# Query-weight rounding in two halves, an earlier diagonal, and four weight roundings moved behind the transition's first copies

### Which function is being tuned?

```python
def ffn(x):                          # x: tokens x 512
    q = x @ Wq                       # 4 heads, 2 halves of 64
    q1, q2 = halves(q)
    s1, i1 = top_k(q1 @ keys1.T, 8)  # 128 keys a half
    s2, i2 = top_k(q2 @ keys2.T, 8)
    scores, idx = top_k(s1 + s2, 8)  # over the 64 pairs, of 4,096 experts
    hidden = silu(x @ e_down[idx].T) * relu(scores)
    return hidden @ e_up[idx]

def branch(u):
    state = butterfly(u @ W_b_rank @ W_b_state)
    return state @ W_c_rank @ W_c_model + D_vec * u

x = x + 0.5 * ffn(layernorm(x))
x = x + branch(layernorm(x))
x = x + 0.5 * ffn(layernorm(x))
```

### What does the change do?

Three things change, and a fourth small order. The rounding and the remainder of the first half of the query weights are made in two halves of 128 columns, one for each pair of heads that the first queries take; between the halves stands the second tile of x, and TensorE waits for each half where it uses it. The diagonal is made in up step 26. Of the four weight roundings that stood at the end of the up steps, two (blocks 2 and 3) move behind the transition's first two copies. In VectorE's order the second x remainder of stage 1 stands ahead of the third tile's statistics.

```diff
+LATE = 4
+DIAG_AT = 26
...
             def query_weights_low(j):
 
-                pool.wait_ge(qk_high, j + 1)
+                pool.wait_ge(qk_high, j)
...
+            def first_weights_high(h):
+
+                act.wait_ge(qk_in[0], 16)
+                cols = slice(h * P, h * P + P)
+                act.copy(wq[:, H, 0, :, cols], wq_raw[:, 0, :, cols]).then_inc(first_high, 1)
...
+            def diagonal():
+                act.wait_ge(att_in, 16 * 5)
+                for block in range(SPARE_BLOCKS - DVE_STEP, SPARE_BLOCKS):
+                    act.wait_ge(*hidden_low_done(0, block))
+                for c in range(KC):
+                    ins = act.activation(diag[:, c, :], ident[:], ACT.Copy, scale=dcol[:, c:c + 1])
+                ins.then_inc(diag_done, 1)
...
             x_rounded(0, 0)
-            query_weights_high(0)
+            first_weights_high(0)
             x_rounded(0, 1)
+            first_weights_high(1)
             query_weights_high(1)
...
-                    if u < STEPS - TAIL and (n := s * ITEMS + STEPS + u + NW) < STAGES * ITEMS:
+                    if s == 0 and u == DIAG_AT:
+                        diagonal()
+                    if u < STEPS - LATE and (n := s * ITEMS + STEPS + u + NW) < STAGES * ITEMS:
                         weights_high(n)
...
-                act.wait_ge(att_in, 16 * 5)
-                for block in range(SPARE_BLOCKS - DVE_STEP, SPARE_BLOCKS):
-                    act.wait_ge(*hidden_low_done(0, block))
-                for c in range(KC):
-                    ins = act.activation(diag[:, c, :], ident[:], ACT.Copy, scale=dcol[:, c:c + 1])
-                ins.then_inc(diag_done, 1)
                 for t in range(NT - 1):
                     branch_x(t)
                     branch_z(t)
+                    if t == 0:
+                        for i in range(NW - LATE, NW - TAIL):
+                            weights_high((s + 1) * ITEMS + i)
...
-            def query_weights_low():
-
-                dve.wait_ge(qk_high, 1)
-                parts = wq[:, :, 0, :, :]
-                dve.tensor_tensor(parts[:, L, :, :], wq_raw[:, 0, :, :], parts[:, H, :, :].bitcast(F32), ALU.subtract).then_inc(first_low, 1)
+            def first_weights_low(h):
+
+                dve.wait_ge(first_high, h + 1)
+                cols = slice(h * P, h * P + P)
+                dve.tensor_tensor(wq[:, L, 0, :, cols], wq_raw[:, 0, :, cols], wq[:, H, 0, :, cols].bitcast(F32),
+                                  ALU.subtract).then_inc(first_low, 1)
...
             x_remainder(0, 0)
-            query_weights_low()
+            first_weights_low(0)
             x_remainder(0, 1)
+            first_weights_low(1)
...
                 x_remainder(1, 0)
+                x_remainder(1, 1)
                 statistics(1, "ffn", 2)
-                x_remainder(1, 1)
...
             def queries(s, pair, h2, heads=(0, 1)):
 
                 pe.wait_ge(x_low, s * NT + 2 * pair + 2)
-                if s == 0:
-                    pe.wait_ge(qk_low, 1) if h2 else pe.wait_ge(first_low, 1)
+                if s == 0 and h2:
+                    pe.wait_ge(qk_low, 1)
                 for h in heads:
+                    if s == 0 and h2 == 0:
+                        pe.wait_ge(first_low, h + 1)
```

More of the change, by code:

```diff
@@ L194, in build_program @@
         qk_low = sem("qk_low")
+        first_high = sem("first_high")
         first_low = sem("first_low")
```

### What did one profiled run look like?

How to read it: one execution, slowest core, us unless ns; L and a number is a source line. 1 busy time by engine, 2 the same in 40 slices (tenths; PEclk the granted TensorE clock), 3 DMA queues, 4 the chain that set the end, 5 groups by cost and what they waited for, 6 DMA issues and landing times.

```text
span 418.8 us, 8569 instructions; the slowest of 8 cores (413.9 to 418.8 us)
## 1 busy us (share of the span) xinstructions
PE 381.8 (91%) x2173; PEld 340.7 (81%) x2173; DVE 336.4 (80%) x843; ACT 227.7 (54%) x573; POOL 232.8 (56%) x242
## 2 busy tenths in 40 slices
PE   6798998989979899998989989999999999989886
PEld 6798988999979676776766989999999887767765
DVE  3679997865469999999866689977654798999995
ACT  2323567685746566566432314777776565655651
POOL 2676654996866788988411100105141358888962
PEclk9898999999999999999989999999999999999999
DMA  6605881865436445556540223737553532644542
GB/s 175 169 1 173 247 280 40 261 212 177 129 116 179 146 152 160 168 179 185 165 147 0 82 72 109 258 100 236 175 161 112 190 116 78 183 129 126 162 138 100
DMA packets 30064, 62.67 MB, mean 150 GB/s; under 512 B 9682, under 2 KB 10322, under 8 KB 30016
## 3 DMA queue, kind: packets, MB, share of 16 engines
q1 hardware_dynamic: 20512, 54.05, 40.9%
q0 software_dynamic: 9504, 8.08, 7.3%
HBM read 79.21 MB, written 9.44 MB: 212 GB/s over the span
## 4 chain that ended last, share of the span: by engine, by line
PE 40%; DVE 23%; issue 17%; ACT 8%; DMA 5%; POOL 5%; DVEq 1%; ACTq 0%; POOLq 0%; SPq 0%
PE B L1008 22%; PE O L1008 6%; PE O L1056 6%; DVE w L885 4%; DVE B L855 4%; DMA rows<-experts,idx 4%; DVE rows L839 4%; ACT w L510 3%; ACT hot L548 2%; PE O L1143 1%; DVE i L722 1%; DVE hid L862 1%; DMA raw<-weights 1%; PE O L1121 1%; DVE v L713 1%
## 5 line engine op out<-in xcount | busy, mean ns | idle before, releaser
L1008 PE MATMUL O<-w,hs 128*128 128x512 f32 x576 | 137.6, 394 | 11.3 <-DVE hs L868 8.0
L1008 PE MATMUL B<-xT,w 128*128 128x384 f32 x768 | 140.5, 339 | 0.0
L1008 PEld LDWEIGHTS O<-w,hs 128*128 128x128 f32 x576 | 106.0, 188 | 41.6 <-issue 20.3
L1008 PEld LDWEIGHTS B<-xT,w 128*128 128x128 f32 x768 | 133.2, 189 | 0.0
L411 POOL DMA_INDIRECT rows<-experts,idx x64 | 77.9, 1217 | 58.9 <-DVE s L749 37.5
L510 ACT CAST w<-raw 128x512 fp32r<-128x512 f32 x128 | 78.5, 618 | 18.9 <-DMA raw<-weights 18.3
L390 POOL TENSOR_TENSOR w<-raw,w 128x512 fp32r<-128x512 f32 x36 | 47.1, 1318 | 41.2 <-ACT w L510 40.9
L397 POOL TENSOR_TENSOR hs<-hid,hs 128x384 fp32r<-128x384 f32 x56 | 58.6, 1051 | 10.5 <-ACT hs L587 9.5
L885 DVE TENSOR_TENSOR w<-raw,w 128x512 fp32r<-128x512 f32 x60 | 62.6, 1043 | 1.2 <-ACT w L510 1.2
L1056 PE MATMUL O<-hot 128*128 128x128 f32 x384 | 47.4, 277 | 8.8 <-ACT hot L548 8.8
L1056 PEld LDWEIGHTS O<-hot 128*128 128x128 f32 x384 | 45.5, 192 | 11.5 <-issue 11.4
(11 more groups left out here) (100 smaller groups left out, 373.1 us busy)
## 6 DMA issues: line engine op xcount, KB each, us to landing
raw<-weights SPq DMA_DIRECT2D x64, 512.0 KB, 4.0
lows<-w SPq DMA_DIRECT2D x16, 512.0 KB, 5.2
w<-lows SPq DMA_DIRECT2D x16, 512.0 KB, 5.1
xres<-x SPq DMA_DIRECT2D x4, 256.0 KB, 6.0
hid<-query_weights SPq DMA_DIRECT2D x2, 512.0 KB, 8.5
rows<-last_expert POOLq DMA_DIRECT2D x2, 512.0 KB, 3.9
rows<-experts,idx POOLq DMA_INDIRECT x64, 4.2
y<-xres SPq DMA_DIRECT2D x4, 256.0 KB, 2.0
```

The costliest lines, as they stand in the source:

```text
L1008: ins = pe.matmul(out, lhs(a), rhs(b), start=first and k == 0, stop=last and k == 2)
```

### How long did it take before?

| what | value |
|---|---|
| device time, median of 3 | 422.28 us (420.55 to 428.78) |
| the profiled execution's own time | 420.32 us |
| its span, slowest core (5) | 418.8 us |
| spans of cores 0 to 7 | 417.6, 414.2, 417.6, 416.2, 413.9, 418.8, 414.8, 417.2 us |
| PE, matmuls (TensorE) | 381.8 us busy, 91% |
| DVE (VectorE) | 336.4 us busy, 80% |
| ACT (ScalarE) | 227.7 us busy, 54% |
| POOL (GpSimd) | 232.8 us busy, 56% |
| granted TensorE clock, core 5, 13.20 to 17.00 us | 0.69 |
| the same, 212.50 to 216.10 us | 0.53 |
| the same, 216.10 to 229.00 us | 1.00 |

### What happened to the run time?

Run time went down by 1.2%.

The changed kernel takes 0.988 of the time of the kernel before (95% interval 0.984 to 0.992); on the 422.28 us of before that is 417.2 us. Its profiled execution took 416.63 us against 420.32 us, and the span of the slowest core went from 418.8 to 415.1 us.

What follows compares the result with a forecast made beforehand. TensorE, busy 91% of the span, idles for ScalarE and VectorE where the change acts. Core 2's gains of 0.5 + 0.5 + 0.7 us cut the slowest span by 2.9 us, 422.28 to about 419.4; predicted 419.3, range 416.6 to 421.8 us.

Steps and rivals of the forecast that it cites:

- The shorter chain of the head: Ahead of the first queries: with half the weight subtraction there, the x remainder comes 0.6 to 0.75 us earlier; 0.7 counted.
- the granted clock of 0.69 there probably stays: First head's queries: TensorE's granted clock was expected to stay at 0.69, so no gain from clock was counted there.
- The wait for the first copy of the transition: Transition: removing TensorE's wait gains 2.0 us plus 1.7 us of clock on core 5, 0.5 us on core 2.
- What held that copy: Transition, core 5: raw-weight wait 4.62 us, rounding two blocks 1.14 us and diagonal 1.28 us stand ahead of the first copy.
- The x remainder ahead of the statistics: Transition: TensorE's 1.0 us wait for the x remainder shrinks by about 0.5 us.
- From cores to the time: Slowest core sets the time: core 2 gains 1.7 us, to 415.9, so the span falls 2.9 us from 418.8.
- The way to the other side: Late roundings hold the second copy, or head's gain is lost and moved loads arrive later; with delayed weight rounding, about 424 us.

### Why was the prediction right in direction and too small in size?

The main cause of the outcome: TensorE stood idle for ScalarE and VectorE at two places, ahead of the first queries and at the transition's first copy. The change cut the first wait from 3.37 to 2.49 us, and on six of eight cores the lower clock behind it as well, and it removed the second wait. In the mean of the eight cores of the profiled executions the first down step starts 1.35 us earlier. The transition, from the end of the up product to the first down step of stage 1, is 1.85 us shorter: 1.15 us of that is the mean wait for the first copy (0.5 to 2.0 us by core), 0.46 us the later wait for the x remainder, and about 0.2 us the clock, which fell behind the wait for the copy on one core only (about 1.6 us there, at a granted 0.53). Everything else together gave 0.31 us, in all 3.5 us of 416.3. With the head's edits alone the mean span fell by 1.6 us on a common chip, with the transition's alone by 1.3 us, each with a standard error of about 0.3; together that is 2.9 us with an error of about 0.5, which can't be told from the 3.5 of a single pair of executions.

- **The forecast.** It was 419.3 us (its own sum gives 419.4), 0.993 of the time before; 0.988 was measured (0.984 to 0.992), about 417.2 us. The direction and the range held; the size was too small, and the forecast ratio lies outside the measured interval. Of the 5.1 us that the ratio is worth, the two profiled executions differ by 3.7. That of before, 420.32 us, was faster than every timed run of its kernel (420.51 us and more), and the other 1.4 us stand in no trace; the interval of the ratio goes from 3.3 to 6.8 us.
- **The shorter chain of the head.** It was taken as 0.7 us for every core, from halving VectorE's subtraction. The idle time ahead of the first queries fell from 3.37 to 2.49 us, 0.88 us. The subtraction gave about 0.55 of it (1.23 to 0.68 us). The other 0.33 us is a term that the prediction left out: ScalarE's rounding ahead of the subtraction was halved too (1.05 to 0.62 us), so VectorE starts earlier.
- **The step that failed: "the granted clock of 0.69 there probably stays".** It went to 1.00 on six of eight cores, and there the 48 matmuls of the first queries took 6.0 us instead of 7.47. Of these 1.5 us, 0.9 us reached the first down step (22.57 us to it on most cores before, 21.67 after); 0.31 us turned into a wait for the low part of the keys, which GpSimd makes. That the clock is the cause was shown by filling 1.8 us of the idle time in the kernel before with unused matmuls: the first queries started no earlier, took 5.99 us on all cores, and the first down step came at 34.30 us, as early as in the changed kernel (34.38). The Trainium skill, "TensorE: Matmul & The Clock Gate", Part 1, says that the array's clock is gated by how busy the engine has been and names a full and a half rate for that, 2.4 and 1.2 GHz. The traces agree: the same matmuls stretch from 6.0 to 7.47 us in a stretch whose granted clock is a mix of the two, 0.69.
- **The wait for the first copy of the transition.** It was counted at 2.0 us and 1.7 us of lost clock on the core that waited longest, and 0.5 us on the one that waited least. The first of these fell from 40.13 to 36.00 us, 4.13 us against 2.0 + 1.7 + 0.5 = 4.2 forecast; the second fell from 37.01 to 36.01, as forecast. All eight cores now need 36.0 us, so no core's raw weights hold the branch any more.
- **What held that copy.** The prediction named three things ahead of it: the wait for raw weights, their rounding and the diagonal. With two roundings moved behind the copies, and the diagonal left in its old place, no core waited for the copy: ScalarE makes the diagonal while TensorE is still in the up product. The early diagonal is not needed for the gain. The wait for the raw weights (4.62 us on the core that waited longest) and the 1.14 us of the roundings themselves moved together and were not told apart.
- **The x remainder ahead of the statistics.** Forecast at 0.5 us, measured 0.46 us (36.46 us without it, 36.00 with it).
- **From cores to the time: a second step that failed.** The sum took core 2, with the small gain of 1.7 us, for the slowest of after as well. It became the fastest instead (417.6 to 409.9 us), and others set the span. What differs between cores in stage 0, 172 to 177 us from the first down step to the end of the up product in either kernel, does not stay with a core: core 3 of the changed kernel spanned 415.1, 409.7 and 413.9 us in three undisturbed executions. What carries over is the gain of the mean core, 3.5 us; the 3.7 us between the slowest spans are close to it. The 2.9 us of the forecast fell short of that, by way of the wrong core and without the clock of the head, and that it came as near as it did is in part luck.
- **The way to the other side.** That the late roundings would hold the second copy, or the moved loads arrive late, did not happen: after the late roundings ScalarE still waited 0.22 us for TensorE at the second copy, and stage 1 took 168.0 us where it had taken 168.2.

Left open: why stage 0 takes 172 us on one core and 177 on another. The traces show part of where it goes: in the changed kernel TensorE waits 6.5 us there for the `hot` tiles, which ScalarE writes, on core 2 (172.0 us) and 8.8 us on core 3 (176.6 us), and from 84 to 90 us it had a granted clock of 1.00 on core 2 and 0.72 on core 3. Why these waits differ was not tried, and they bear on which core is slowest more than the change does.

### What carries over to other kernels?

When TensorE idles for a short chain, read the duration of the matmuls right behind the wait against the same matmuls elsewhere: here 7.47 us beside 6.00 showed that the wait of 3.37 us cost another 1.5 us in clock. An engine that serves the critical path should not have a wait for a transfer in its program ahead of that service when the transfer's result is needed much later; two roundings moved behind two copies removed 0.5 to 3.7 us by core. With several cores, forecast the gain of the mean core and don't pin the end on the core that was slowest in one execution.

### What did the runs show of the hardware?

The length of the idle time alone did not decide whether the clock fell. After 3.3 to 3.4 us of idle, all eight cores of the kernel before ran the first queries in 7.46 to 7.48 us, but with only the roundings moved, which touches nothing of the head, two cores ran them in 5.99 us after 3.37 us. After 2.49 us six cores of the changed kernel kept the full clock and two did not; after 1.59 to 1.62 us, with the unused matmuls in the gap, all eight kept it.

What went along with it in these traces is how long the 32 matmuls of the identity at the start of the program had taken. After 2.5 to 2.9 us of idle, in the changed kernel and with the head's edits alone, the four cores on which they took 5.20 to 5.49 us lost the clock, and the twelve with 6.02 to 6.65 us kept it. After 3.3 to 3.5 us, in the kernel before and in the two kernels with transition edits alone, the 21 cores with 5.25 to 6.33 us lost it, and the two with 6.40 and 6.65 us kept it; one core with 6.59 us idled 4.50 us and lost it. With the unused matmuls in the gap all eight kept it at 5.49 to 6.58 us. This is an order in the traces; no run here changed the start by itself.

The Trainium skill, "TensorE: Matmul & The Clock Gate", Part 1, says that the gate's window runs freely and doesn't start with the kernel, so that the moment of a change varies by run. The cores that differ here after the same idle time are in line with that.

The fill was also shorter than planned: 16 matmul instructions on the identity took 1.95 us.
